# Source attention of 97 edge columns gathered from memory by GpSimd, the rest picked by one-hot matmuls, in a graph attention kernel

## What was changed

Units are cut to 59 (4 in tile 0, 5 in each of tiles 1 to 11), for columns 0 to 294. The 97 columns left are fetched by GpSimd, one indirect DMA a column (128 rows of 8 numbers from `d_node`), into a new buffer `late`: 25 ahead of the first divide, then 9 ahead of each multiply and 9 behind the divide that follows it, in the rounds of tiles 4, 6, 8 and 10. `spread_heads` waits for all of them and copies `late` into `asrc`. TensorE waits for the bias rows ahead of the bias matmuls of tile 0, no longer ahead of the stage.

```diff
-    FIRST_UNITS, NEXT_UNITS, BUSY = 4, 7, 11
+    FIRST_UNITS, NEXT_UNITS, BUSY, PARTS = 4, 5, 11, 7
+    AHEAD, EACH = 25, 18
+    PICKED = FIRST_UNITS + NEXT_UNITS * BUSY
+    FROM = PICKED * UCOLS
...
     def units(t):
-        a = 0 if t == 0 else min(UNITS, FIRST_UNITS + NEXT_UNITS * (t - 1))
-        return range(a, min(UNITS, FIRST_UNITS + NEXT_UNITS * t))
+        a = 0 if t == 0 else min(PICKED, FIRST_UNITS + NEXT_UNITS * (t - 1))
+        return range(a, min(PICKED, FIRST_UNITS + NEXT_UNITS * t))
...
+        late = sb("late", [P, EC - FROM, 2 * HEADS])
...
+            def sources(first, count):
+                for c in range(first, min(first + count, EC)):
+                    gather(late[:, c - FROM, :], d_node, src1[:, c:c + 1], first_in)
+
+            sources(FROM, AHEAD)
             divide(0)
             for t in sorted(quant):
                 o = quant[t]
                 if t == BUSY + 7:
                     pool.wait_ge(segmax_out, 16)
                     highest(range(0, 5))
+                if t < BUSY:
+                    sources(FROM + AHEAD + o * EACH, EACH // 2)
                 multiply(o)
                 if o + 1 < KC:
                     divide(o + 1)
+                if t < BUSY:
+                    sources(FROM + AHEAD + o * EACH + EACH // 2, EACH // 2)
...
             def spread_heads():
-                dve.wait_ge(first_in, 16)
+                dve.wait_ge(first_in, 16 * (1 + EC - FROM))
+                nc.vector.tensor_copy(asrc[:, FROM:EC, :], late[:, :, 0:HEADS])
                 dve.wait_ge(head_in, 16)
...
-                for s in range(NEXT_UNITS):
+                for s in range(PARTS):
                     if s < len(todo):
                         unit(todo[s])
...
+                if t == 0:
+                    pe.wait_ge(bias3_in, 16)
                 for half in range(2):
                     cols = slice(half * 512, (half + 1) * 512)
                     last = nc.tensor.matmul(xp_ps[j][:, cols], ones3[:, :], bias3[:, cols], start=False, stop=True)
                 last.then_inc(xp_done, 1)
 
             pe.wait_ge(table_ready, 1)
-            pe.wait_ge(bias3_in, 16)
```

More of the change, by code:

```diff
@@ L817, in units @@
     def units(t):
-        a = 0 if t == 0 else min(UNITS, FIRST_UNITS + NEXT_UNITS * (t - 1))
-        return range(a, min(UNITS, FIRST_UNITS + NEXT_UNITS * t))
-    assert units(BUSY)[-1] == UNITS - 1 and len(units(BUSY + 1)) == 0
+        a = 0 if t == 0 else min(PICKED, FIRST_UNITS + NEXT_UNITS * (t - 1))
+        return range(a, min(PICKED, FIRST_UNITS + NEXT_UNITS * t))
+    assert units(BUSY)[-1] == PICKED - 1 and len(units(BUSY + 1)) == 0 and FROM < EC
     ctx = ExitStack()
@@ L963, in _ @@
                 for u in units(t):
-                    if u % 2 == 0 and u // 2 + LB < BATCHES:
+                    if u % 2 == 0 and u // 2 + LB <= (PICKED - 1) // 2:
                         load_digits(u // 2 + LB)
@@ L1249, in unit @@
                 selected = select(u)
-                if u % 2 == 0 and u // 2 + 2 < BATCHES:
+                if u % 2 == 0 and u // 2 + 2 <= (PICKED - 1) // 2:
                     prepare(u // 2 + 2)
@@ L1497, in _ @@
                     pe.wait_ge(ends_ready, 1)
-                    pe.wait_ge(gat_kept, UNITS)
+                    pe.wait_ge(gat_kept, PICKED)
                     for a in range(4):
```

## The computation

```python
xp = (layernorm(x) @ W).reshape(N, 4, 256)
a_src = einsum('nhc,hc->nh', xp, att_src)
a_dst = einsum('nhc,hc->nh', xp, att_dst)
e = leaky_relu(a_src[src] + a_dst[dst], 0.2)     # a_src[src]: 4 numbers for each edge
m = segment_max(e, dst)
ee = exp(e - m[dst]);  z = segment_sum(ee, dst)
out = relu(segment_sum(xp[src] * ee / z[dst], dst) + bias)
x = x + out
x = x + (mx_quantize(layernorm(x)) @ mx_quantize(weight).T + ffn_bias)
```

## Baseline

| what | value |
|---|---|
| profiled execution | 1556.63 us, span 1554.8 us |
| granted clock, mean of the run | 0.964 |
| busy over the span | PE 1385.8, DVE 1254.4, ACT 855.1, POOL 697.9 us |
| ScalarE begins to copy out the sum of tile 0, 1, 2, 3 | 162.16, 185.38, 206.32, 228.76 us |
| the same of tile 4, 5, 6, 7 | 248.50, 266.49, 288.15, 305.18 us |
| the same of tile 8, 9, 10, 11 | 326.71, 343.88, 364.96, 379.93 us |
| the same of tile 12, 13, 14 | 391.85, 402.85, 418.49 us |
| one-hots and masks of two units, VectorE (225 to 500 us) | 543 + 411 ns |
| 48 matmuls of a tile, PE busy | 382 ns each as modelled, pipelined: 199.5 us for 858 |
| one scan of `spread_heads`, VectorE | 952 ns, 8 of them |
| VectorE's copies of low halves in a tile | 1280 and 1219 ns |

### Profiler output for the unedited kernel

One profiled execution on the slowest core, in us unless ns is written; L12 is line 12 of the kernel. 1 busy time (PEld: TensorE's weight loads), 2 busy tenths in 40 slices (PEclk: granted clock), 3 DMA queues, 4 the chain that ended last, 5 costly groups with the idle time before them and its releaser, 6 DMA issues. The chain is left out here.

```text
span 1554.8 us, 36733 instructions
## 1 busy us (share of the span) xinstructions
PE 1385.8 (89%) x10949; PEld 962.5 (62%) x10949; DVE 1254.4 (81%) x2681; ACT 855.1 (55%) x2181; POOL 697.9 (45%) x630
## 2 busy tenths in 40 slices
PE   7997878888999867899999999999997099999997
PEld 5785444554444356788888888888886044444443
DVE  7887888888984276787888888878887899999990
ACT  3665111111234376888888888888885334434421
POOL 1002601000136078776666676667674244444441
PEclk9998999999999989999999999999999589999999
DMA  6784754442345277999898989898997547766643
GB/s 221 265 275 145 246 176 141 141 141 90 122 177 177 106 246 272 316 318 337 305 348 309 336 315 343 315 330 317 336 319 268 181 136 166 176 184 179 155 73 46
DMA packets 111652, 351.84 MB, mean 226 GB/s; under 512 B 24594, under 2 KB 24866, under 8 KB 111324
## 3 DMA queue, kind: packets, MB, share of 16 engines
q0 software_dynamic: 69504, 223.72, 43.9%
q1 hardware_dynamic: 38716, 126.30, 23.7%
q10 hardware_dynamic: 3360, 0.91, 0.2%
HBM read 307.14 MB, written 68.88 MB: 242 GB/s over the span
## 5 line engine op out<-in xcount | busy, mean ns | idle before, releaser
L1684 PE MATMUL sum_ps<-xg,wgt 128*128 128x256 f16 x5280 | 602.3, 273 | 55.8 <-DMA xg<-d_xp,tables 25.5
L1656 ACT ACTIVATE wgt<-hot,tables 128x128 f16<-128x128 f16 x1760 | 543.8, 388 | 106.8 <-DVE hot L1595 68.8
L1684 PEld LDWEIGHTS sum_ps<-xg,wgt 128*128 128x128 f16 x5280 | 501.8, 98 | 119.7 <-ACT wgt L1656 44.7
L1571 POOL DMA_INDIRECT xg<-d_xp,tables x432 | 429.9, 995 | 185.0 <-issue 138.6
L1466 PE MATMUL xp_ps<-w,xh 128*128 128x512 f16 x1200 | 283.2, 386 | 15.6 <-DMA gbias<-d_bias 8.3
L1637 DVE TENSOR_TENSOR acc<-sum_ps,acc 128x1024 f32 x220 | 269.4, 1225 | 0.0
L2053 PE MATMUL fmm_ps<-wdT,tables 128*128 128x512 f16 x1200 | 265.1, 381 | 0.0
L2053 PEld LDWEIGHTS fmm_ps<-wdT,tables 128*128 128x128 f16 x1200 | 115.8, 98 | 148.0 <-issue 13.4
L1466 PEld LDWEIGHTS xp_ps<-w,xh 128*128 128x128 f16 x1200 | 113.3, 99 | 143.8 <-issue 19.9
L1396 ACT ACTIVATE xp<-xp_ps,half_scale 128x1024 f16<-128x1024 f32 x25 | 27.8, 1113 | 295.2 <-PE xp_ps L1480 295.2
L1603 DVE TENSOR_TENSOR wgt<-hot,tables 128x512 f16<-128x512 f16 x440 | 168.5, 428 | 0.1
(11 more groups left out here) (300 smaller groups left out, 1522.3 us busy)
## 6 DMA issues: line engine op xcount, KB each, us to landing
d_xnT<-xnT SPq DMA_DIRECT2D x25, 512.0 KB, 2.9
tables<-d_lo SPq DMA_DIRECT2D x40, 320.0 KB, 3.7
d_xp<-xp SPq DMA_DIRECT2D x25, 512.0 KB, 2.6
d_own<-xp_own SPq DMA_DIRECT2D x25, 512.0 KB, 4.0
own_row<-d_own SPq DMA_DIRECT2D x25, 512.0 KB, 4.3
wdT<-in_x_dram SPq DMA_DIRECT2D x24, 512.0 KB, 4.1
xnT<-d_xnT SPq DMA_DIRECT2D x24, 512.0 KB, 5.0
xr<-in_x_dram SPq DMA_DIRECT2D x24, 512.0 KB, 5.5
```

The costliest lines, as they stand in the source:

```text
L1571: nc.gpsimd.indirect_dma_start(out=xg[s][u][:, :, :].rearrange("p a n -> p (a n)"), out_offset=None, in_=d_xp, in_offset=bass.IndirectOffs ...
L1656: last = nc.scalar.activation(wgt[j % WB][u][:, h, :], hot[j % TURN][u][:, :], ACT.Copy, scale=col(numT[:, h, :], u, k))
L1684: last = nc.tensor.matmul(sum_ps[s][:, h * C:(h + 1) * C], w[u][:, a * HEADS + h, :], x[u][:, b, h * C:(h + 1) * C], start=(u == 0 and h % ...
```

## Timing with the edit

Faster: a run takes 0.89% less time than it did.

The changed kernel took 1541.48 us (median of 9 runs, 1539.07 to 1544.25); the kernel before took 1554.91 us beside it (10 runs). The ratio is 0.9911, 95% interval 0.9900 to 0.9923: 13.4 us gained. The profiled execution took 1543.77 us, span 1542.1 us.

The account below looks back on a forecast made before the run. Tiles 1 to 11 were taken as paced by VectorE where weights are rounded and by TensorE in odd tiles. The sum 6 + 21 - 14 = 13 us gained gave 1546 us, range 1534 to 1556.

Parts of the forecast that it names:

- VectorE's time for twenty units: Tiles 4 to 10: a unit costs VectorE 1.82 us, so two units fewer per tile gain about 21 us.
- The split: Even tiles, paced by VectorE, lose 3.6 us from 21 us; odd ones, paced by TensorE, fall from 17 to 15.0 us.
- The first pause: Tile 4: VectorE waits for the first divide behind 25 gathers ending at 225 us; only 6 us is kept.
- the step on what tiles 0 to 3 gain: Tiles 0 to 3 shorten by 8.3 us of bias wait and three times 3.6 us; divide wanted at about 215 us.
- The second pause: Tile 12: the last nine gathers, behind the divide at 379.3 us, delay `spread_heads`; about 14 us is lost.
- The clock: The two pauses might lower TensorE's clock, making the 13 us gain a little less.
- The way to a loss: Gathers take 1.7 us beside VectorE's work, first divide 10 us later, last wait 20 us: 1563 us; slower: 0.09.

## Looking back

### Why the prediction was right, and which of its terms were off

The forecast was 1546 us, 1534 to 1556, faster; the kernel takes 1541.5 us, 13.4 us less than the kernel before beside it, and the forecast gain was 13 us. Most of the 4.5 us between 1546 and 1541.5 us is the starting point: the forecast began from 1558.4 us for the kernel before, which took 1554.9 us beside the changed one.

**The main cause: VectorE's time for twenty units.** A unit is five columns of edges, picked by 15 small matmuls on TensorE, then masked and reduced by VectorE. The change takes two of seven units away from each of tiles 1 to 10 of the projection, and VectorE's work for them set the length of these tiles. Tiles 5 to 10 fell from 116.5 to 98.4 us. When VectorE alone got the work of seven units back, those tiles took 113.8 us and the whole kernel 1569.6 us, ratio 1.0079 to the kernel before; when TensorE alone got it back, they took 99.2 us and the kernel 1544.9 us (0.9915, against 0.9911 for the change). The forecast took 3.6 us from each tile that rounds weights and 2.1 us from each other, 5.7 us for two. Two together lost 6.0 us (18.0 us for six).

The split was wrong. Tile 8, which rounds weights, fell from 21.5 to 15.5 us; tile 9 took 17.2 us before and 17.4 after. The forecast had tiles that round weights paced by VectorE and the others by TensorE; in the changed kernel it is the other way round. TensorE waits for nothing in tile 8, while in tile 7 it waits 1.3 us for VectorE's half of the input and 1.4 us for sums that VectorE has not yet taken out of PSUM:

```profile
273.29 1.47 PE L1480 MATMUL xp_ps<-w,xh 128*128 128x512 f16 x6 [1.34 <-DVE xh L1106]
279.10 0.82 PE L1465 MATMUL gat_ps<-table,oh 128*128 128x100 bf16 x15 [0.43 <-DVEq L1100]
284.10 0.82 PE L1465 MATMUL gat_ps<-table,oh 128*128 128x100 bf16 x15 [0.93 <-DVEq L1100]
```

So only the pair can be forecast from VectorE's work: 2 x 2 x 1.82 us is 7.3 us less work, of which 6.0 us came out as time. That the two wrong halves added up to nearly the right pair was in part luck. The same reversal shows in tile 11, for which the forecast had no change: it has five units in both kernels and grew from 15.0 to 16.7 us, and TensorE waits 2.0 us for VectorE in it.

**The first pause: the step on what tiles 0 to 3 gain was wrong, and harmless.** The forecast had 8.3 us in tile 0 from moving TensorE's wait for the bias rows and 3 x 3.6 us from units in tiles 1 to 3, GpSimd's first divide for the rounding of weights wanted at 215 us, and GpSimd free for it at 225 us. Tile 0 ended 0.3 us earlier, tiles 1 to 3 together were 7.9 us shorter, and the divide was wanted at 220.3 us. In the kernel before, with that wait moved and nothing else, the time was 0.9991 of before (0.9977 to 1.0005), no gain that can be told, and TensorE waited 6.46 us for VectorE's table at the same place. All this did no harm because GpSimd came later still: it was free at 226.3 us, as the sum of 25 x 1.27 us behind the load said. The gain kept at that point was 231.6 - 226.4 = 5.2 us, against 6 us forecast. In tile 4 the late divide costs 4.2 us: with all gathers left out it takes 14.5 us, with them 18.7 us. By the end of tile 11 the kernel without gathers was only 3.0 us ahead.

**The second pause: forecast 14 us, measured 12 to 15.** The last nine gathers stand behind a divide that VectorE releases only at the end of tile 11, and VectorE's next task in tile 12 needs them. VectorE waited 12.2 us. The forecast had 11.4 us of issue and 2.5 us of landing; from the end of the last issue to VectorE's copy it was 1.3 us. TensorE then waited 13.2 us for the input of tile 13, which took 15.0 us longer than before. With the nine gathers issued between the first multiply and the second divide, where GpSimd stood idle for 11.8 us, VectorE's wait is gone, TensorE's is 0.9 us and the kernel takes 1532.6 us (0.9842): the position of nine instructions is worth about 11 us, half of what the fewer units brought. That run also shows that the later tiles have little slack to take the pause up: 12.0 of the 13.9 us by which tiles 12 to 24 had grown were recovered.

**The clock.** The forecast expected the pauses to lower it a little. Behind the pause of 13.2 us the 48 matmuls of tile 13 took 12.27 us, and 10.53 us in the kernel that has no such pause: 1.7 us. The granted clock is 0.84 of full speed (2.4 GHz) in those 13 us and 1.00 in the 28 us behind them. But the kernel without the pause has its drop one tile later: there TensorE waits 1.4 and 1.7 us for VectorE before the matmuls of tile 14, which take 13.30 us at a granted clock of 0.79 (10.53 us in the changed kernel). The kernel before has nearly the same two waits there, 1.2 and 1.7 us, and its matmuls take 10.53 us; what makes the difference no run here shows. In these traces, at least, the clock is no net cost of the pause. The lines are the changed kernel's (two) and that of the kernel with the nine gathers earlier:

```profile
379.00:392.00 13.00, 12.51 (x50) 5.14 (x50) 12.67 (x15) 0.00 (x0) 1.91 (x1) 0.84 0.34 121
392.00:420.00 28.00, 24.91 (x124) 11.75 (x122) 25.34 (x43) 9.66 (x10) 3.83 (x2) 1.00 0.32 114
382.00:395.40 13.40, 13.30 (x49) 5.42 (x50) 10.87 (x26) 0.00 (x0) 1.92 (x2) 0.79 0.64 225
```

(These are busy times by stretch: length, TensorE, its weight loads, VectorE, ScalarE, GpSimd, then the granted clock.)

The clock moved in tiles 5 to 10 too. These are the kernel before and the changed kernel with TensorE's work back, which give TensorE the same matmuls:

```profile
248.50:364.96 116.46, 101.98 (x955) 59.52 (x955) 102.79 (x159) 21.39 (x21) 11.48 (x6) 0.97 0.40 138
242.56:341.73 99.17, 97.17 (x954) 58.47 (x953) 82.63 (x122) 21.41 (x22) 64.58 (x54) 1.00 0.47 148
```

TensorE is 4.8 us longer at work at 0.97 than at 1.00. With VectorE's work back the clock is 0.96. In tile 8 of the kernel before, TensorE waits 3.1 us for VectorE, and six matmuls behind that take 2.44 us and not 1.46, at a granted clock of 0.81 from 317.5 to 326.7 us:

```profile
320.54 1.41 PE L1451 MATMUL gat_ps<-table,oh 128*128 128x100 bf16 x15 [3.14 <-DVEq L1087]
321.75 2.44 PE L1466 MATMUL xp_ps<-w,xh 128*128 128x512 f16 x6
```

So some of what VectorE's units cost may come by way of TensorE's clock; no run here separates the two.

**The way to a loss did not come.** It needed 1.7 us for a gather beside VectorE's work. The 97 gathers took 1.08 us and 0.30 us of issue on the average. Seven took about 1.66 us. Leaving all of them out did not shorten tiles 5 to 10 (100.0 us without, 98.4 us with), but it also moved GpSimd's multiply onto VectorE's making of one-hots, which then took 1.58 us and not 0.55; in the four of the six tiles where that makes no difference the gathers cost 0.4 us together. The Trainium skill, "DMA: Bandwidth & Descriptors", section "SWDGE vs HWDGE vs iDMA", says that VectorE in a two-port mode locks GpSimd out of the SBUF state in which it writes its descriptors; that would fit the few long ones, but no run here separates it.

The section "Anatomy of one DMA — SWDGE (gpsimd) path" of the same page of the Trainium skill gives a fixed cost of about 2.0 us for one such DMA. The trace agrees: the last gather starts at 366.99 us and VectorE's copy of its data at 369.27 us, 2.3 us later.

The sum, by the trace: 5.2 us kept at the first divide (forecast 6), 22.1 us between it and the end of tile 10 (27.3 - 5.2; forecast 21), 1.8 us lost in tile 11 (forecast 0), 13.9 us lost in tiles 12 to 24 (forecast 14), which is 11.6 us at the end of the projection; the spans differ by 12.7 us.

### What to carry to other kernels

Work moved to an idle engine cost little here while it ran (0.4 us in four tiles); it cost where that engine's queue puts it ahead of, or behind, something that another engine waits for. Lay each batch into a gap that the timeline shows, and look for the last batch before the reader: behind an instruction that itself waits for the reader's engine it can't be early. And ask of a wait that is to be removed what the engine would wait for next: 8.3 us of TensorE's wait for the bias rows were 6.5 us of a wait for VectorE's table. Which engine paces coupled stages is not told by which is the busier; give each its old work back alone and see. And compare whole periods: here tiles come in pairs, and single tiles traded places while the pair kept its sum.

### What was not expected of the hardware

TensorE, busy for 90% of tiles 4 to 10, took up 9.4 us more of matmuls for 3.2 us of time, while VectorE, busy for 81%, could not hide its own: 21.7 us more of its work in tiles 5 to 10 made them 15.4 us longer. The kernel with TensorE's work back was 3.5 us later at the end of the projection in its trace, but within its interval of the changed kernel by the times.

Without the gathers tiles 5 to 10 were 1.6 us longer than with them. The traces show where: a VectorE instruction of 0.55 us that began while GpSimd multiplied took 1.58 us, and the gathers had kept the two apart. Taking work from an engine moves its other instructions too.
